# Sixteen-head attentions with two heads side by side on the rows of TensorE

**Profiler page.** How to read it: one execution, slowest core, us unless ns; L and a number is a source line. 1 busy time by engine, 2 the same in 40 slices (tenths; PEclk the granted TensorE clock), 3 DMA queues, 4 the chain that set the end, 5 groups by cost and what they waited for, 6 DMA issues and landing times. The chain is left out here.

```text
span 4138.2 us, 55142 instructions
## 1 busy us (share of the span) xinstructions
PE 3420.9 (83%) x18602; PEld 2189.3 (53%) x18602; DVE 2330.9 (56%) x5829; ACT 1486.8 (36%) x2152; POOL 713.2 (17%) x693
## 2 busy tenths in 40 slices
PE   6678999799999589997599588779957999956992
PEld 5432333378888354554466344368844333335882
DVE  6667888532224547776411477654356888845333
ACT  0134666522233044554111122123413666622441
POOL 0100000011213200000166100015320000026536
PEclk9887999999999798999599789879978999967996
DMA  3145822022247152220544200034526122125775
GB/s 112 47 122 174 256 65 59 26 108 103 71 158 242 44 190 57 72 72 24 173 69 87 54 16 10 6 107 145 152 75 178 49 64 58 39 91 168 241 208 169
DMA packets 250821, 430.65 MB, mean 104 GB/s; under 512 B 48454, under 2 KB 170502, under 8 KB 248358
## 3 DMA queue, kind: packets, MB, share of 16 engines
q1 hardware_dynamic: 162694, 287.79, 22.8%
q0 software_dynamic: 38912, 92.32, 8.0%
q10 hardware_dynamic: 48960, 47.20, 3.4%
HBM read 269.74 MB, written 186.78 MB: 110 GB/s over the span
## 5 line engine op out<-in xcount | busy, mean ns | idle before, releaser
L1045 DVE TENSOR_REDUCE a_nm<-a_pR 128x1 f32<-128x512 f32 (+3 forms) x1536 | 876.6, 617 | 150.7 <-PE a_pR L911 80.9
L1008 ACT ACTIVATE a_P<-a_pST 128x1024 f32<-128x1024 f32 (+3 forms) x768 | 663.1, 914 | 403.9 <-PE a_pST L934 254.5
L911 PE MATMUL a_pR<-a_ks,a_qs 96*128 96x512 bf16 (+3 forms) x1536 | 550.9, 371 | 35.4 <-DVE a_pO L1036 28.5
L934 PE MATMUL a_pST<-a_qs,a_ks 99*128 99x512 bf16 (+3 forms) x1536 | 435.4, 356 | 6.8 <-DMA a_qs<-a_dm 5.5
L911 PEld LDWEIGHTS a_pR<-a_ks,a_qs 96*128 96x128 bf16 x1536 | 144.8, 98 | 449.7 <-DVE a_nm L1045 304.0
L948 PE MATMUL a_pO<-a_P,a_V 128*17 128x512 f32 (+3 forms) x3072 | 364.6, 547 | 1.4 <-ACT a_P L1008 1.3
L934 PEld LDWEIGHTS a_pST<-a_qs,a_ks 99*128 99x128 bf16 x1536 | 149.8, 99 | 137.8 <-ACT a_P L1008 12.7
L2589 PE MATMUL m0s_pY<-m0s_W,m0s_hT 128*128 x768 | 177.4, 385 | 0.2 <-issue 0.2
L1622 POOL DMA_INDIRECT m1e_rows<-m_dxn,m_token x64 | 61.8, 966 | 633.2 <-POOLq L1468 614.0
L2046 PE MATMUL m3s_pH<-m3s_W,m3s_xTs 128*128 x704 | 169.8, 384 | 0.0
L1714 DVE TENSOR_SCALAR m1e_y<-m1e_pY,m_gain 128x256 f32<-128x256 f32 x64 | 31.0, 484 | 225.3 <-PE m1e_pY L1676 225.3
(11 more groups left out here) (537 smaller groups left out, 6417.1 us busy)
## 6 DMA issues: line engine op xcount, KB each, us to landing
a_qs<-a_dq SPq DMA_DIRECT2D x576, 64.0 KB, 2.3
m0s_rows<-expert_rows SPq DMA_DIRECT2D x48, 512.0 KB, 4.1
m3s_rows<-expert_rows SPq DMA_DIRECT2D x88, 256.0 KB, 3.5
expert_y<-m3s_ysb ACTq DMA_DIRECT2D x88, 256.0 KB, 3.6
a_dq<-a_qp SPq DMA_DIRECT2D x72, 256.0 KB, 4.4
a_dk<-a_kp SPq DMA_DIRECT2D x72, 256.0 KB, 2.4
a_ks<-a_dk SPq DMA_DIRECT2D x96, 192.0 KB, 3.1
a_ks<-a_dk SPq DMA_DIRECT2D x96, 128.0 KB, 3.0
```

Source lines behind the costliest of these rows:

```text
L911: last = nc.tensor.matmul(o[:, 0:keys], a.qs[0:KS, slot, j, t * P:(t + 1) * P], a.ks[0:KS, slot, j, 0:keys], start=True, stop=not causal)
L934: last = nc.tensor.matmul(o[:, lo:S], a.ks[0:KM, slot, 2 * pair + j, kt * P:(kt + 1) * P], a.qs[0:KM, slot, 2 * pair + j, lo:S], start=Tru ...
L1008: nc.scalar.activation(Pb[:, k % 2, 2 * pair:2 * pair + 2, lo:S], pST[:, pair, :, lo:S], ACT.Exp, scale=float(DH) ** -0.5).then_inc(s.exp, 1)
L1045: nc.vector.tensor_reduce(nm[:, step % 2, t, j:j + 1], bank(unit)[:, 0:keys], AX.X, ALU.max, negate=True).then_inc(s.used_dve, 1)
```

**Timings so far.**

| what | value |
|---|---|
| median of three runs | 4144.91 us |
| profiled execution | 4139.94 us (span 4138.2 us) |
| TensorE, VectorE, ScalarE busy over the span | 83%, 56%, 36% |
| row maxima read by VectorE (L1045) | 1536, 876.6 us busy |
| matmuls of the first score pass (L911) | 1536, 550.9 us busy |
| matmuls of the second score pass (L934) | 1536, 435.4 us busy |
| value product (L948) | 3072, 364.6 us busy |
| exponentials (L1008) | 768, 663.1 us busy |

**Reference program.**

```python
xq, xk, xv = (proj(q, wq), proj(k, wk), proj(v, wv))
scores = jnp.einsum('bhqd,bhkd->bhqk', xq, xk) / math.sqrt(HD)
causal = jnp.tril(jnp.ones((seqlen, seqlen), dtype=bool))
scores = jnp.where(causal[None, None], scores, -jnp.inf)      # layer 1 alone
probs = jax.nn.softmax(scores.astype(jnp.float32), axis=-1).astype(xq.dtype)
out = jnp.einsum('bhqk,bhkd->bhqd', probs, xv)
out = out.transpose(0, 2, 1, 3).reshape(bsz, seqlen, DM)
return jnp.einsum('bsd,ed->bse', out, wo)
```

**Patch.** The contraction is laid out anew. One head takes rows 0 to 63 of TensorE and its neighbour rows 64 to 127. The left tiles (`ql`, `kl`) hold four products of parts (64 rows), the right ones (`qr`, `kr`) the other two and the three rows of the maximum (35 rows). The first pass takes the left four products alone; the second takes two matmuls per head, left and right, that add up in PSUM. Maxima come in pairs of heads (`max_unit`), two pairs per key tile in place of four single ones, and a pair takes both of its banks before it starts. The causal mask is applied in two halves of 64 columns per head. The parts are stored four times per batch in place of three, so that a group comes with 12 loads (9 before). The diff without the projection's semaphore counts, stores and constants:

```diff
@@ -409,9 +409,10 @@
 
 
 
-PAIRS = ((0, 0), (0, 1), (0, 2), (1, 0), (1, 1), (2, 0))
-KS = DH * len(PAIRS)
-KM = KS + 3
+Q_ROWS, K_ROWS = (0, 1, 2, 0), (0, 1, 0, 2)
+HALF = P // 2
+KR = 2 * DH
+KM = KR + 3
 VW = DH + 1
 NG = B * HG
 RING = 6
@@ -439,31 +440,35 @@
         a.tag, a.kind, a.gate, a.wts = tag, kind, gate, wts
         a.Wo = sb(tag + "_Wo", [P, NC, D])
         a.V = sb(tag + "_V", [P, B, NT, NH, VW])
-        a.qs, a.ks = sb(tag + "_qs", [P, RING, 4, S], BF16), sb(tag + "_ks", [P, RING, 4, S], BF16)
+        a.ql, a.kl, a.qr, a.kr = (sb(f"{tag}_{n}", [P, RING, 2, S], BF16) for n in ("ql", "kl", "qr", "kr"))
         a.w = norm_scratch(sb, tag, B * NT)
         a.s_slot = [sem(f"{tag}_slot{n}") for n in range(RING)]
         if kind == "causal":
             a.mask_q, a.mask_k = sb(tag + "_mask_q", [P, P], BF16), sb(tag + "_mask_k", [P, P], BF16)
+            a.half_q, a.half_k = sb(tag + "_half_q", [P, 2, P], BF16), sb(tag + "_half_k", [P, 2, P], BF16)
         if kind == "self":
             a.w = a.w._replace(rstd=g.rstd2)
-        a.d = {n: nc.dram_tensor(f"{tag}_d{n}", (B, 3, P, NC, S), BF16, kind="Internal").ap() for n in "qk"}
+        a.d = {n: nc.dram_tensor(f"{tag}_d{n}", (B, 4, P, NC, S), BF16, kind="Internal").ap() for n in "qk"}
         projecting_heads(nc, g, sem, a)
         attending(nc, g, sem, a)
 
 
 def load_group(sp, a, n):
 
     b, hg = divmod(n, HG)
-    slot, own = n % RING, slice(4 * hg, 4 * hg + 4)
-    for m, (r, _) in enumerate(PAIRS):
-        part = a.d["q"][b, r].rearrange("(d l) c t -> d (l c) t", d=DH)
-        sp.dma_start(a.qs[DH * m:DH * m + DH, slot], part[:, own, :]).then_inc(a.s_slot[slot], 16)
-    for m, parts in ((0, 3), (3, 2), (5, 1)):
-        part = a.d["k"][b, 0:parts].rearrange("r (d l) c t -> (r d) (l c) t", d=DH)
-        sp.dma_start(a.ks[DH * m:DH * (m + parts), slot], part[:, own, :]).then_inc(a.s_slot[slot], 16)
-
-
-GROUP_LOADS = 16 * (len(PAIRS) + 3)
+    slot, own, two = n % RING, slice(2 * hg, 2 * hg + 2), 2 * DH
+    for c in range(2):
+        at = c * HALF
+        q, k = (a.d[name][b].rearrange("r (d l) c t -> c (r d) l t", d=DH)[c][:, own] for name in "qk")
+        for tile, rows, part in ((a.ql, slice(at, at + two), q[0:two]), (a.ql, slice(at + two, at + HALF), q[0:two]),
+                                 (a.kl, slice(at, at + two), k[0:two]), (a.kl, slice(at + two, at + HALF), k[DH:DH + two]),
+                                 (a.qr, slice(at, at + two), q[two:2 * two]), (a.kr, slice(at, at + two), k[two:2 * two])):
+            sp.dma_start(tile[rows, slot], part).then_inc(a.s_slot[slot], 16)
+GROUP_LOADS = 16 * 12
 
 
 def projecting_heads(nc, g, sem, a):
...
@@ -828,14 +842,18 @@
         return out
 
 
+    def max_unit(i):
+        return 2 * (i // (2 * NT)) + i % 2, i % (2 * NT) // 2
     order = []
     for step in range(STEPS):
         for kt in range(NT):
             if step < NG:
-                order += [("max", step, NT * kt + i) for i in range(3)]
+                order += [("max", step, NT * kt + i) for i in range(2)]
             order += extras(step, kt)
             if step < NG:
-                order.append(("max", step, NT * kt + 3))
+                order += [("max", step, NT * kt + i) for i in range(2, 4)]
     place = {unit: n for n, unit in enumerate(order)}
     by_act = [unit[0] in ("turn", "front") for unit in order]
     count = [sum(by_act[:n + 1]) if by_act[n] else n + 1 - sum(by_act[:n + 1]) for n in range(len(order))]
@@ -873,10 +891,12 @@
                 def max_rows(n):
                     u = n % 2
                     wait_used(sp, ("turn", n, 0))
-                    wait(sp, mr[u], 16 * (n // 2))
+                    wait(sp, mr[u], 32 * (n // 2))
                     sp.dma_start(d_max[u], mTb[:, u]).then_inc(mw[u], 16)
                     sp.wait_ge(mw[u], 16 * (n // 2) + 16)
-                    sp.dma_start(a.qs[KS:KM, n % RING], d_max[u].rearrange("(r h) t -> r h t", h=4)).then_inc(mr[u], 16)
+                    for c in range(2):
+                        rows = a.qr[c * HALF + KR:c * HALF + KM, n % RING]
+                        sp.dma_start(rows, d_max[u].rearrange("(r l c) t -> c r l t", l=2, c=2)[c]).then_inc(mr[u], 16)
 
                 for n in range(NG):
                     max_rows(n)
...
@@ -899,20 +919,34 @@
                         wait_used(pe, order[n])
                     return bank(unit)
 
+                def own_rows(j, rows=HALF):
+                    return slice(j % 2 * HALF, j % 2 * HALF + rows)
+                def masked(o, at, j, mask):
+                    for h in range(2):
+                        last = nc.tensor.matmul(o[:, at + h * HALF:at + (h + 1) * HALF], mask[own_rows(j), h],
+                                                g.identb[own_rows(j), own_rows(j)], start=False, stop=h == 1)
+                    return last
                 def maxima(step, i):
                     if step >= NG:
                         return
-                    j, t = divmod(i, NT)
                     slot = step % RING
                     if i == 0:
                         pe.wait_ge(a.s_slot[slot], GROUP_LOADS * (step // RING + 1))
-                    o = take(("max", step, i))
-                    keys = (t + 1) * P if causal else S
-                    last = nc.tensor.matmul(o[:, 0:keys], a.qs[0:KS, slot, j, t * P:(t + 1) * P],
-                                            a.ks[0:KS, slot, j, 0:keys], start=True, stop=not causal)
+                    outs = [(take(("max", step, i + c)), *max_unit(i + c)) for c in range(2)]
+                    for o, j, t in outs:
+                        keys = (t + 1) * P if causal else S
+                        last = nc.tensor.matmul(o[:, 0:keys], a.ql[own_rows(j), slot, j // 2, t * P:(t + 1) * P],
+                                                a.kl[own_rows(j), slot, j // 2, 0:keys], start=True, stop=not causal)
+                        if not causal:
+                            last.then_inc(s.S, 1)
                     if causal:
-                        last = nc.tensor.matmul(o[:, t * P:keys], g.identb[:], a.mask_q[:], start=False, stop=True)
-                    last.then_inc(s.S, 1)
+                        for o, j, t in outs:
+                            masked(o, t * P, j, a.half_k).then_inc(s.S, 1)
 
                 def turn_maxima(n):
                     pe.wait_ge(s.mm, n + 1)
@@ -927,15 +961,19 @@
                     lo = kt * P if causal else 0
                     e = 2 * (n * NT + kt) + pair
                     if kt == 0 and pair == 0:
-                        pe.wait_ge(mr[n % 2], 16 * (n // 2) + 16)
+                        pe.wait_ge(mr[n % 2], 32 * (n // 2) + 32)
                     wait(pe, s.exp, e - 1)
                     for j in range(2):
-                        o = pST[:, pair, j]
-                        last = nc.tensor.matmul(o[:, lo:S], a.ks[0:KM, slot, 2 * pair + j, kt * P:(kt + 1) * P],
-                                                a.qs[0:KM, slot, 2 * pair + j, lo:S], start=True, stop=not causal)
-                        if causal:
-                            last = nc.tensor.matmul(o[:, lo:lo + P], g.identb[:], a.mask_k[:], start=False, stop=True)
-                    last.then_inc(s.ST, 1)
+                        nc.tensor.matmul(pST[:, pair, j, lo:S], a.kl[own_rows(j), slot, pair, kt * P:(kt + 1) * P],
+                                         a.ql[own_rows(j), slot, pair, lo:S], start=True, stop=False)
+                    for j in range(2):
+                        last = nc.tensor.matmul(pST[:, pair, j, lo:S], a.kr[own_rows(j, KM), slot, pair, kt * P:(kt + 1) * P],
+                                                a.qr[own_rows(j, KM), slot, pair, lo:S], start=False, stop=not causal)
+                        if not causal:
+                            last.then_inc(s.ST, 1)
+                    if causal:
+                        for j in range(2):
+                            masked(pST[:, pair, j], lo, j, a.half_q).then_inc(s.ST, 1)
 
                 def values(k):
                     n, kt = divmod(k, NT)
@@ -982,10 +1020,8 @@
                         maxima(step, NT * kt)
                         if 0 <= n < NG:
                             scores(n, kt, 1)
-                        maxima(step, NT * kt + 1)
                         if 0 <= k - 1 < NG * NT:
                             values(k - 1)
-                        maxima(step, NT * kt + 2)
                         for what, i, j in extras(step, kt):
                             if what == "turn":
                                 turn_maxima(i)
@@ -995,7 +1031,7 @@
                                 turn_back(i, j)
                             else:
                                 project_output(i, j)
-                        maxima(step, NT * kt + 3)
+                        maxima(step, NT * kt + 2)
 
             @block.scalar
             def _(act):
@@ -1004,7 +1040,7 @@
```

(38 more changed lines are left out.)

**Predicted.** TensorE was taken to set the pace and to stall between pairs under the new order. Two full attentions at 50 us more each and the causal one at 45 gave 145 us more: 4290 us, range 4180 to 4400.

**Effect.** Slower: a run takes 4.2% more time than it did.

The kernel takes 4315.65 us with the change (median of four runs, 4311.84 to 4320.65) against 4142.27 us before: a ratio of 1.042, 95% interval 1.0398 to 1.0441. The profiled execution's span is 4317.7 us, 179.5 us more than before.

What follows compares the result with a forecast made beforehand.

Steps and rivals of the forecast that it cites:

- That a pair streams in the time of one: Attention key tiles: paired matmuls leave six passes of eight, 2.38 us from 2.81, taking 55 us from each full attention.
- The way from pair to pair: Key tile: matmul start to reduction 0.43 us, reduction 0.69, release and weights some 0.12; 1.24 us in all.
- The stall: Between a tile's last pair and the next tile's first: TensorE has about 0.7 us of work and stalls 0.5 us.
- the tile without extra work: Full attention: the cycle becomes 1.24 + 0.645 + 1.085 = 2.97 us, about 20 us more per full attention.
- What hangs on VectorE's other work: Full attentions, where VectorE splits maxima, normalises or adds outputs between pairs: the stall grows, estimated at another 30 us.
- The causal attention: Causal attention: doubled mask matmuls and the same stall, some 45 us more.
- What the sum left out: The sum counted only the three attentions: 50 + 50 + 45 = 145 us more.
- The way to a faster kernel that was named: Attentions: VectorE's queue hides the stall; some 30 us less per full one, 15 causal, 4070 us; faster by over 0.2%: 0.11.

**Why the prediction was right.**

The main cause: TensorE waits for VectorE between two pairs of maxima (a pair is the first-pass matmuls of two neighbouring heads), and that wait is larger than what the side-by-side matmuls save. In the three attentions it rose from 1.2 to 252.0 us, while TensorE's busy time over their stretches fell by only 113 us (1245.65 to 1132.25); the kernel went from 4142 to 4316 us, where 4290 had been forecast. Two runs show that the order of the work does most of it and not the new rows. With pairs that take two banks each, but one head at a time as before, the kernel took 4336.73 us. With two heads on the two halves of the rows, but single maxima in the old places, it took 4179.7 us. A tile, below, is a key tile, a quarter of a group of four heads; each attention has 128.

- **That a pair streams in the time of one.** Right. Two matmuls of 512 columns on rows 0 to 63 and 64 to 127 last 0.39 us together and give way to the next pair after 0.21 to 0.23 us. Under the new order the side-by-side matmuls are worth 4336.73 - 4315.65 = 21 us: some 45 within the attentions, which lost 193.4 us without them and 148.5 with them, less the cost of the new layout outside.
- **The way from pair to pair, forecast as 1.24 us.** Measured 1.26: 0.42 from the first matmul of a pair to its reduction and 0.84 from there to the next pair. It is the same 1.26 us with the new order in the old rows, and with the first pair moved behind the second score call, as it must be if it hangs on VectorE alone.
- **The stall, forecast as 0.5 us, and the tile without extra work, 2.97 us.** Measured 0.44 us of idle time and 3.00 us, from 2.82; in 128 tiles that is 23 us per full attention, where 20 had been forecast. Moving the first pair behind the second score call gave TensorE 0.43 us more work within the 1.26 us: the tile fell to 2.57 us and the kernel to 4228.08 us.
- **What hangs on VectorE's other work, estimated at 30 us per full attention.** Right in kind and near in size: the stages grew by 61.6 us (layer 0) and 48.8 us (layer 3) where 50 each had been summed, so that 38.6 and 25.8 us are left beside the plain stall. In layer 0, 8.3 us of them are another wait, for which the forecast had no term: the second score pass waits for the rows of the maxima to come back from memory, 13.8 us against 5.5 before. It belongs to the new layout, since with the layout alone it is 26.1 us; why these loads come later there was not tested. Of the 7.4 us that a batch of layer 0 lost, the four tiles that normalise account for 2.5 and the two that add outputs for 2.6, as the tile times show. VectorE's queue puts that work ahead of the maxima that TensorE waits for.
- **The causal attention, estimated at 45 us.** Measured 38.1. The doubled mask matmuls are no large part of it: with the new layout, masks included, under the old order this stage was 2.5 us shorter than before the change. Neither these 45 us nor the 30 above were worked out from rows; that the attentions came to 148.5 us in sum, where 145 had been forecast, is partly luck.
- **What the sum left out.** Outside the attentions the kernel lost 31.0 us, for which the forecast had no term. With the new order alone this part grew by 0.4 us, with the new layout alone by 31.6, so it belongs to the layout, which outside the attentions changes stores and loads. The trace shows where most of it lies. The loads of four groups stand in SyncE's queue ahead of the context of the next batch. Nine loads per group were issued in about 4.2 us, twelve take 5.6 us (a group every 5.64 us in the longest run of loads), and TensorE's waits for that context rose from 33.4 to 50.9 us. Just ahead of the causal attention stand eight more loads for the halved masks, and TensorE's wait before its first matmul there rose from 7.9 to 12.5 us. This split was read from the trace; no run took a part of it away by itself.
- **The way to a faster kernel that was named: VectorE's queue hides the stall, the attentions fall to VectorE's own busy time, 4070 us.** Its size did not follow from the rows: down to VectorE's busy time, layer 0's stretch would lose 460 - 380.53 = 79 us, not 30. It did not come. As the trace reads, a pair finds VectorE idle or busy with something else, and only one filled bank is left while the next pair waits for two. When each matmul of a pair waited for its own bank alone, the kernel took 4259.56 us, so the joint wait is 56 us of the loss, most of it in the tiles in which VectorE also splits the maxima.

The Trainium skill, in TensorEngine Tiling (Array Packing), PSUM Bottleneck, says that tiling speeds up TensorE but not the reading of PSUM, which may become the bottleneck after a fourfold speedup. The trace agrees with the first part: in layer 0's stretch TensorE was busy 36 us less (442.55 to 406.69) and VectorE 2 us more (380.53 to 382.73). But VectorE, busy 382.73 of 521 us, was not full: here the limit was the time from one pair through VectorE to the next, not the amount that it had to read.

**What to carry to other kernels.**

Before operations are paired, measure the way from one pair to the next through the engine that empties their banks, and count what the pairing engine has to do in that time. Here 0.7 us of work could not cover 1.26 us, although each pair had become twice as cheap. Where the pairs stand in the queue, and whether a pair waits for its banks jointly, can be worth more than the pairing itself.

**What was not expected of the hardware.**

Two heads need not be issued as a pair to stream side by side. With the new rows and single maxima in their old places, the tile without extra work took 2.48 us against 2.82 before. Timeline of that kernel:

```profile
548.22 5.63 DVE L1083 TENSOR_REDUCE a_nm<-a_pR 128x1 f32<-128x512 f32 x9
...
551.15 1.05 PE L986 MATMUL a_pO<-a_P,a_V 128*17 128x512 f32 x8
...
552.14 0.39 PE L943 MATMUL a_pR<-a_kl,a_ql 64*128 64x512 bf16 x2
...
552.80 0.38 PE L943 MATMUL a_pR<-a_kl,a_ql 64*128 64x512 bf16 x1
552.80 0.59 PE L967 MATMUL a_pST<-a_ql,a_kl 64*128 64x512 bf16 x2
...
553.63 0.62 PE L986 MATMUL a_pO<-a_P,a_V 128*17 128x512 f32 x4
```

The single maximum on one half of the rows and the first matmul of the score call on the other start at the same 552.80. The last maximum of a tile and the first of the next, now one behind the other on opposite halves, pair up as well (the row at 552.14, two matmuls in 0.39 us). The tile then runs at VectorE's pace: nine reductions back to back in 5.63 us are about 0.62 us each, and four of them make 2.48 us (551.15 to 553.63). In layer 3 this stage was 11.0 us shorter than before the change. In layer 0 it was 15.6 us longer: there TensorE waited 26.1 us for the rows of the maxima to come back from memory, 5.5 us before.
